# A list scheduler for the queues of the first two weight tiles in an eight-core layer

## The chip, the cores and the metric

The kernel runs on the 8 cores of one Trainium2 chip, with the 16,384 tokens split evenly: each core has 2048 tokens and all the weights. The time of a run is the device time of its slowest core, in microseconds (us). Before the change the median of three runs is 2032.52 us.

## The reference

x is 16,384 tokens by 4096 features; both weight matrices are 4096 by 4096.

```python
xn = layernorm(x)                                   # over the 4096 features, eps 1e-5
s  = einsum('bsk,nk->bsn', xn, W * block_mask)      # a 32x32 block counts if its mask sum > 0
y  = xn @ W_base.T + b_base
z  = einsum('bth,erh->bter', xn, lora_A[active])    # 4 active experts of 16, rank 8
alpha = softmax(log(prior + 1e-12) + logits)        # logits = xn @ router_W.T + router_b, active ones
g  = silu(y + sum over e of alpha_e * SCALING * z_e @ lora_B_e.T)
out = x + s * g
```

## The kernel before

Everything is computed transposed: features lie on the partitions, tokens on the free dimension. A core's tokens form four blocks t of 512 (NT, TB). Each block is held as 32 chunks of 128 features in the bf16 tensor `xn`. The 4096 outputs form 32 tiles i of 128. For each tile and block there are two groups of 32 matmuls (128 x 128 weights, 512 tokens): Y, with the base weights, and S, with the masked weights. `main_group` writes one group (line 437 is its matmul, line 451 the extra lora matmul that closes a Y bank). Y takes its weights from `wb_quarter` (load of 512 KB, cast to bf16 on ScalarE, line 395), S from `wm_mult` (load, multiplication with the block mask on VectorE, line 429). The mask comes from `mk_quarter` (load of the int32 mask, sums over 32 on VectorE, line 404) and `mk_mm` (one matmul and a compare). Weights of a tile live in one of three buffers `wt`. `y_evict` and `s_evict` take the banks: VectorE multiplies by 1/sigma (`rbc`), ScalarE does Silu, GpSimd multiplies (470) and adds the residual (487) and stores.

Block t needs its statistics first. `chunk_pair` (line 323) loads two chunks of x (512 KB), casts them (ScalarE, 329), squares them (even pairs on VectorE, 334; odd pairs on GpSimd from the float32 data, 339), and adds sums (344) and squares (353) by matmuls with ones. `stats_finish` makes mean and 1/sigma and centres the block in place (VectorE, 378). `lora_prep` selects the active rows of lora_A and the router (508, 516) and of lora_B (537). `z_mm` (553) makes z and logits, `alpha_a` and `alpha_b` the softmax weights by small float32 matmuls (568, 612) and small VectorE steps.

All loads go through `load` on SP's queue, into a ring of staging slots of 512 KB: four tiles `stg` and, until block 3 is loaded, eight more that lie in block 3's part of `xn` (`ring["size"]`, 12 and then 4). SP issues them in order, and a load waits until its slot's last reader is done. The `Builder` keeps, for each engine, operations in the order in which the Python code names them. It derives the waits from resources known by name: a slot is `st0` to `st11`, and the tiles `st4`, `st16` and `st128` of `plan_select` are named by their own names too. The order of the first two weight tiles with the four blocks' preparation is written out by hand (lines 627 to 707). After that a loop over i from 1 runs S of tile i, then Y and S of the following tiles, with loads for the next tile between the groups. The three constants are loaded on ScalarE's queue in `plan_consts`.

## Time and profile before

| | us |
|---|---|
| median of 3 runs | 2032.52 |
| profiled execution, its time | 2033.65 |
| its span (core 1, the slowest) | 2032.1 |
| spans of the 8 cores | 2022.6 to 2032.1 |
| PE busy in the span | 1927.2 |
| VectorE, ScalarE, GpSimd busy | 570.8, 313.8, 550.0 |

The profile is of one execution on its slowest core. PE is TensorE's matmuls, DVE is VectorE, ACT is ScalarE, POOL is GpSimd, SP is the engine that issues loads. PEclk or "granted clock" is the share of TensorE's full rate that was granted: 1.00 is 2.4 GHz, 0.50 is 1.2 GHz. Busy time of PE at the lower rate is longer for the same work. Idle time is put down to what ended it (its releaser). Times in the views are from the start of the span.

### The profile page before, as it was taken

The page shows a single profiled execution, that of the slowest core. Times are in us where ns is not written, and L with a number is a line of the kernel's source. Part 1 is how long each engine was busy: PE and PEld are TensorE (multiplying, and loading weights), DVE is VectorE, ACT ScalarE, POOL GpSimd, SP SyncE. Part 2 cuts the span into 40 slices and gives each one's busy share as a digit, 9 for nine tenths or more (in the row PEclk, how much of TensorE's full clock was granted, in tenths as well). Part 3 has the DMA queues.
Part 4 walks back from the last instruction along what each step waited for, and adds up shares of the span by engine and source line. Part 5 has one row for each costly group of instructions (what it writes and reads, how often), then busy time and mean ns, then how long its engine had stood idle before and what let it go on. Part 6 is the DMA issues. An engine that isn't in the chain of part 4 may idle for free.

```text
span 2032.1 us, 23975 instructions; the slowest of 8 cores (2022.6 to 2032.1 us)
## 1 busy us (share of the span) xinstructions
PE 1927.2 (95%) x8876; PEld 861.9 (42%) x8876; DVE 570.8 (28%) x703; ACT 313.8 (15%) x366; POOL 550.0 (27%) x420
## 2 busy tenths in 40 slices
PE   4767888999999999999999999999999999999998
PEld 1232333444444444444444444444444444444443
DVE  3424253222222222222222222222222222222220
ACT  4434311111111111100111111101101111111100
POOL 3304312322222222222222222222322222222222
PEclk9979998999999999999999999999999999999999
DMA  8961436444434555444444445544445444555420
GB/s 253 319 200 54 137 131 219 130 136 162 149 125 152 166 166 166 146 141 130 153 150 132 149 161 166 166 162 146 128 137 162 149 128 151 166 166 166 146 83 26
DMA packets 95028, 308.57 MB, mean 152 GB/s; under 512 B 11584, under 2 KB 11840, under 8 KB 94912
## 3 DMA queue, kind: packets, MB, share of 16 engines
q1 hardware_dynamic: 84240, 273.19, 42.8%
q0 software_dynamic: 10240, 33.56, 4.1%
q8 instruction: 71, 1.16, 0.2%
q14 instruction: 45, 0.37, 0.1%
q10 hardware_dynamic: 432, 0.29, 0.1%
HBM read 273.44 MB, written 33.55 MB: 151 GB/s over the span
## 4 chain that ended last, share of the span: by engine, by line
PE 91%; DMA 3%; DVE 2%; issue 1%; POOL 1%; ACT 1%; ACTq 0%; DVEq 0%; SPq 0%; POOLq 0%
PE pb L437 86%; PE pb L553 1%; PE pb L451 1%; POOL rbc L339 1%; DMA xn<-rt 1%; DMA stg<-x 1%; DVE xn L378 1%; PE pb L353 1%; DMA actv_sb<-actv 0%; DMA stg<-mkp 0%; ACT xn L329 0%; PE pb L344 0%; DVE pooled L404 0%; DVE wt L429 0%; ACT gt L532 0%
## 5 line engine op out<-in xcount | busy, mean ns | idle before, releaser
L437 PE MATMUL pb<-xn,wt 128*128 128x512 bf16 x8192 | 1804.5, 380 | 12.6 <-ACT wt L395 5.5
L437 PEld LDWEIGHTS pb<-xn,wt 128*128 128x128 bf16 x8192 | 799.7, 98 | 988.1 <-issue 39.3
L487 POOL TENSOR_TENSOR xr<-gt,xr 128x512 f32<-128x512 f32 x128 | 253.8, 1983 | 515.0 <-DVE gt L484 515.0
L470 POOL TENSOR_TENSOR gt<-gt,rbc 128x512 f32<-128x512 f32 x128 | 161.9, 1266 | 737.0 <-ACT gt L467 737.0
L464 DVE TENSOR_TENSOR gt<-pb,rbc 128x512 f32<-128x512 f32 x128 | 88.5, 692 | 593.9 <-PE pb L451 593.9
L467 ACT ACTIVATE gt<-gt,cf_sb 128x512 f32<-128x512 f32 x128 | 92.3, 722 | 890.7 <-DVE gt L464 890.6
L484 DVE TENSOR_TENSOR gt<-pb,gt 128x512 f32<-128x512 f32 x128 | 88.2, 689 | 493.4 <-PE pb L437 479.3
L395 ACT CAST wt<-stg 128x1024 bf16<-128x1024 f32 x120 | 123.9, 1033 | 620.1 <-PE pb L437 437.6
L404 DVE TENSOR_REDUCE pooled<-stg 128x32 bf16<-128x1024 int32 x124 | 150.4, 1213 | 30.6 <-DMA stg<-mkp 30.1
L429 DVE TENSOR_TENSOR wt<-stg,msk 128x1024 bf16<-128x1024 f32 x128 | 155.8, 1221 | 0.8 <-DMA stg<-wp 0.6
L490 POOL DMA_DIRECT2D out<-xr x128 | 72.3, 565 | 74.6 <-POOL xr L487 70.8
L416 DVE TENSOR_SCALAR msk<-pb 128x128 bf16<-128x128 f32 x32 | 9.3, 292 | 185.4 <-PE pb L412 185.4
L339 POOL TENSOR_TENSOR rbc<-stg 128x1024 bf16<-128x1024 f32 x17 | 32.9, 1932 | 87.4 <-PE pb L353 67.2
L451 PE MATMUL pb<-zw,lB 128*128 128x512 bf16 x128 | 48.6, 381 | 6.2 <-DVE zw L618 6.2
L344 PE MATMUL pb<-xn,cb_sb 128*128 128x512 bf16 x128 | 41.4, 408 | 13.5 <-ACT xn L329 13.5
L339 POOL TENSOR_TENSOR rbc<-xn 128x1024 bf16<-128x1024 f32 x15 | 29.1, 1938 | 63.7 <-DMA xn<-x 50.3
L334 DVE TENSOR_TENSOR sqb<-xn 128x1024 bf16<-128x1024 bf16 x32 | 27.2, 850 | 64.5 <-ACT xn L329 37.1
L378 DVE TENSOR_TENSOR xn<-xn,nm 128x1024 bf16<-128x1024 bf16 x64 | 40.9, 711 | 0.4
L353 PE MATMUL pb<-rbc,cb_sb 128*128 128x512 bf16 x64 | 20.6, 406 | 17.2 <-POOL rbc L339 17.2
L329 ACT CAST xn<-stg 128x1024 bf16<-128x1024 f32 x33 | 33.5, 1041 | 5.9 <-DMA stg<-x 5.2
L329 ACT CAST xn<-xn 128x1024 bf16<-128x1024 f32 x31 | 31.6, 1042 | 10.8 <-DMA xn<-x 10.6
L553 PE MATMUL pb<-xn,lA 128*36 128x512 bf16 x128 | 30.5, 400 | 0.0
(65 smaller groups left out, 181.8 us busy)
## 6 DMA issues: line engine op xcount, KB each, us to landing
stg<-wp SPq DMA_DIRECT2D x128, 512.0 KB, 4.7
stg<-mkp SPq DMA_DIRECT2D x124, 512.0 KB, 6.9
stg<-wbp SPq DMA_DIRECT2D x120, 512.0 KB, 6.1
xr<-x SPq DMA_DIRECT2D x128, 256.0 KB, 6.6
out<-xr POOLq DMA_DIRECT2D x128, 256.0 KB, 4.3
stg<-x SPq DMA_DIRECT2D x33, 512.0 KB, 6.7
xn<-x SPq DMA_DIRECT2D x31, 512.0 KB, 14.4
xn<-wbp SPq DMA_DIRECT2D x8, 512.0 KB, 17.7
```

What stands on the lines that cost most here:

```text
L339: lambda e, s=sq, v=v: e.tensor_tensor(s, v, v, ALU.mult),
L395: lambda e, v=v, q=q, ws=ws: e.copy(wt[ws][:, q * 1024:(q + 1) * 1024], v),
L404: return e.tensor_reduce(pooled[:, q * 32:(q + 1) * 32], v.rearrange("p (r c) -> p r c", c=32), mybir.AxisListType.X, ALU.add)
L429: return e.tensor_tensor(o, i1, i2, ALU.mult)
L437: return e.matmul(pb[bank][:], wt[ws][:, kc * 128:(kc + 1) * 128], xkc(t, kc), start=(kc == 0), stop=(kc == NK - 1 and lora is None and no ...
L451: return e.matmul(pb[bank][:], lB[:, i * 128:(i + 1) * 128], zw[:, t * TB:(t + 1) * TB], start=False, stop=True)
L464: lambda e: e.tensor_mul(g, pb[bank][:], rb),
L467: lambda e: e.activation(g, g, AF.Silu, bias=b_sb[:, i:i + 1], scale=1.0),
L470: lambda e: e.tensor_tensor(g, g, rb, ALU.mult),
L484: lambda e: e.tensor_mul(g, pb[bank][:], g),
L487: lambda e: e.tensor_tensor(xr[k][:], g, xr[k][:], ALU.add),
L490: lambda e: e.dma_start(out=d_out[i, t], in_=xr[k][:]),
```

## The change

The Python code no longer fixes the order of the operations of the first part. All operations get an estimated length (a table `LEN` by tag, such as 1.04 for a cast of x, 1.63 for a load of 512 KB, 0.216 for a matmul) and a number in program order. `cut_here` marks the end of the first part: Y and S of tile 0, Y of tile 1, and all preparation. Up to there `order` places the operations by list scheduling: at each step it takes, over all engines, the ready operation that can start earliest (the lower number if equal); on engines other than TensorE an earlier-numbered ready operation that could start within 0.15 us goes first. Loads keep the order of a queue of their own (`ask`, `pump`). After the cut, operations stand in program order as before.

The other parts: the slots' resources are called `stg0` to `stg11`. Loads are asked for in an order written once (x of block 0 with the constants behind its fourth load, base weights 0, router and lora_A, x of block 1, base weights 1, lora_B, mask 0, weights 0, x of block 2; then four slots and x of block 3, mask 1, weights 1). Squares of all pairs are on VectorE, from the bf16 chunks. Constants go on SP's queue. `plan_select` comes after the statistics of block 0. z's matmuls take 128 weight columns (`lA` is padded) where they took 36. The buffers `gt` of the first groups are handed out by a table `GI`. The program order of the first part also changed, as the end of the diff shows; the lines that it replaces are 627 to 707 of the kernel above.

```diff
+    def order(self):
+        lists = {e: [] for e in self.ENGS}
+        head = self.all[:self.cut]
+        left, users, end = {}, {}, {}
+        for o in head:
+            ds = {d.n: d for d in o.deps}
+            left[o.n] = len(ds)
+            for d in ds.values():
+                users.setdefault(d.n, []).append(o)
+        clock = {e: 0.0 for e in self.ENGS}
+        dma = 0.0
+        ready = {e: [] for e in self.ENGS}
+        syncq = deque(o for o in head if o.eng == "sync")
+
+        def est(o):
+            t = clock[o.eng]
+            for d in o.deps:
+                lag = 0.0 if d.eng == o.eng else 0.1
+                t = max(t, end[d.n] + lag)
+            return t
+
+        for o in head:
+            if left[o.n] == 0 and o.eng != "sync":
+                ready[o.eng].append(o)
+        done = 0
+        while done < len(head):
+            best = None
+            for e in self.ENGS:
+                cand = ready[e]
+                if e == "sync":
+                    cand = [syncq[0]] if syncq and left[syncq[0].n] == 0 else []
+                for o in cand:
+                    t = est(o)
+                    k = (t, o.n)
+                    if best is None or k < best[0]:
+                        best = (k, o)
+            (t, _), o = best
+            if o.eng == "sync":
+                syncq.popleft()
+            else:
+                near = [p for p in ready[o.eng] if p.n < o.n and est(p) < t + 0.15]
+                if near and o.eng != "tensor":
+                    o = min(near, key=lambda p: p.n)
+                    t = est(o)
+                ready[o.eng].remove(o)
+            clock[o.eng] = t + o.cost
+            if o.inc is not None and o.inc[1] == 16:
+                clock[o.eng] = t + self.COST["sync"]
+                dma = max(dma, t + 0.6) + o.cost
+                end[o.n] = dma + 1.6
+            else:
+                end[o.n] = clock[o.eng]
+                if o.eng == "tensor":
+                    end[o.n] += 0.15
+            lists[o.eng].append(o)
+            done += 1
+            for u in users.get(o.n, ()):
+                left[u.n] -= 1
+                if left[u.n] == 0 and u.eng != "sync":
+                    ready[u.eng].append(u)
+        for o in self.all[self.cut:]:
+            lists[o.eng].append(o)
+        return lists
...
-    def load(src, tag, dt=None, eng="sync"):
-        k = ring["n"] % ring["size"]
-        ring["n"] += 1
-        v = slots[k] if dt is None else slots[k].bitcast(dt)
-        B.op(eng, lambda e, v=v, s=src: e.dma_start(out=v, in_=s),
-             writes=[f"st{k}"], inc=(f"sst{k}", 16), tag=tag)
-        return f"st{k}", v
+    held = set()
+    queue = deque()
+    staged = {}
+
+    def ask(key, src, dt=None):
+        queue.append((key, src, dt))
+
+    def pump():
+        while queue:
+            key, src, dt = queue[0]
+            if key == "four":
+                ring["size"], ring["n"] = 4, 0
+                queue.popleft()
+                continue
+            if key[0] == "c":
+                queue.popleft()
+                B.op("sync", lambda e, d=dt, s=src: e.dma_start(out=d, in_=s),
+                     writes=[key[1]], inc=(f"c_{key[1]}", 16), tag="ld_" + key[1])
+                continue
+            if key[0] == "r":
+                k = (4 * key[1] + key[2]) % 3
+                if f"xr{k}" in held:
+                    return
+                queue.popleft()
+                held.add(f"xr{k}")
+                B.op("sync", lambda e, k=k, s=src: e.dma_start(out=xr[k][:], in_=s),
+                     writes=[f"xr{k}"], inc=(f"sxr{k}", 16), tag="xr%d_%d" % key[1:])
+                continue
+            k = ring["n"] % ring["size"]
+            if k in held:
+                return
+            queue.popleft()
+            ring["n"] += 1
+            held.add(k)
+            v = slots[k] if dt is None else slots[k].bitcast(dt)
+            B.op("sync", lambda e, v=v, s=src: e.dma_start(out=v, in_=s),
+                 writes=[f"stg{k}"], inc=(f"sst{k}", 16), tag="_".join(map(str, key)))
+            staged[key] = (k, v)
...
     def plan_consts():
-        for dst, src, nm_ in [(cf[:], d_cf, "cf"), (cb[:], d_cb, "cb"),
-                              (actv[:], d_act, "act")]:
-            B.op("scalar", lambda e, d=dst, s=src: e.dma_start(out=d, in_=s),
-                 writes=[nm_], inc=(f"c_{nm_}", 16), tag=f"ld_{nm_}")
+        B.op("sync", lambda e: e.dma_start(out=cb[:], in_=d_cb),
+             writes=["cb"], inc=("c_cb", 16), tag="ld_cb")
         B.op("vector", lambda e: e.memset(epsb[:], EPS_LN), writes=["epsb"], tag="eps")
         B.op("vector", lambda e: e.memset(zw[:], 0.0),
              writes=[f"zw{t}" for t in range(NT)], tag="zw0")
         B.op("vector", lambda e: e.memset(selp[:], 0.0), writes=["selp"], tag="sel0")
+        B.op("vector", lambda e: e.memset(lA[:, NK * 36:], 0.0), writes=["lA"], tag="la0")
...
+    def x_ask(t):
+        for j in range(16):
+            ask(("x", t, j), d_x[t][:, j * 1024:(j + 1) * 1024])
+
+    def x_cast(t, j):
+        k, st, v = take("x", t, j)
         dst = xpair(t, j)
         wr = [f"xn{t}_{j}"]
         if t == 3:
-            wr.append(f"st{4 + j // 2}")
+            wr.append(f"stg{4 + j // 2}")
         B.op("scalar", lambda e, d=dst, v=v: e.copy(d, v),
              reads=[st], writes=wr, tag=f"xc{t}j{j}")
+        drop(k)
+
+    def x_stat(t, j):
+        dst = xpair(t, j)
         if j % 2 == 0:
             sq, sqn = sqb[:], "sqb"
-            B.op("vector",
-                 lambda e, s=sq, d=dst: e.tensor_mul(s, d, d),
-                 reads=[f"xn{t}_{j}"], writes=[sqn], tag=f"sqd{t}j{j}")
         else:
             sq, sqn = rbc[:, t * TB:(t + 1) * TB].bitcast(BF16), f"rb{t}"
-            B.op("gpsimd",
-                 lambda e, s=sq, v=v: e.tensor_tensor(s, v, v, ALU.mult),
-                 reads=[st], writes=[sqn], tag=f"sqp{t}j{j}")
+        B.op("vector", lambda e, s=sq, d=dst: e.tensor_mul(s, d, d),
+             reads=[f"xn{t}_{j}"], writes=[sqn], tag=f"sqd{t}j{j}")
         for h in range(2):
             kc = 2 * j + h
             B.op("tensor",
@@ -345,8 +461,8 @@
...
+    GI = {(0, 0): 0, (0, 1): 1, (1, 0): 2, (1, 1): 3, (0, 2): 0, (1, 2): 1,
+          (0, 3): 0, (1, 3): 0}
+
     def y_evict(i, t, bank):
...
+    def z_fn(t, kc):
+        return lambda e: e.matmul(pb[5][:], lA[:, kc * 36:kc * 36 + 128],
+                                  xkc(t, kc), start=(kc == 0), stop=(kc == NK - 1))
...
 
-    def pairs(t, js):
+
+
+    def close(i, t, bank):
+        lora_close(t, i, bank)
+        y_evict(i, t, bank)
+
+    def stats(t, js):
         for j in js:
-            chunk_pair(t, j)
-
+            x_cast(t, j)
+            x_stat(t, j)
+
+    def norm(t):
+        mean_neg(t)
+        variance(t)
+        for j in range(16):
+            centre(t, j)
+            if j == 3:
+                stats_rstd(t)
+
+    def z_alpha(t):
+        z_mm(t)
+        z_evict(t)
+        alpha_a(t)
+        alpha_b(t)
     plan_consts()
+    x_ask(0)
+    queue.insert(4, (("c", "cf"), d_cf, cf[:]))
+    queue.insert(5, (("c", "act"), d_act, actv[:]))
+    for q in range(4):
+        wb_ask(0, q)
+    la_ask()
+    x_ask(1)
+    for q in range(4):
+        wb_ask(1, q)
+    lb_ask()
+    for q in range(4):
+        mk_ask(0, q)
+    for q in range(4):
+        wm_ask(0, q)
+    xr_ask(0, 0)
+    xr_ask(0, 1)
+    x_ask(2)
+    xr_ask(0, 2)
+    queue.append(("four", None, None))
+    x_ask(3)
+    for q in range(4):
+        mk_ask(1, q)
+    for q in range(4):
+        wm_ask(1, q)
+    xr_ask(0, 3)
+    for q in range(4):
+        wb_ask(2, q)
+        mk_ask(2, q)
+    for i in range(1, NN):
+        if i > 1:
+            for t in range(NT):
+                if i + 1 < NN:
+                    wb_ask(i + 1, t)
+                    mk_ask(i + 1, t)
+                if t >= 1:
+                    xr_ask(i, t - 1)
+        else:
+            for t in range(3):
+                xr_ask(1, t)
+        for t in range(NT):
+            if t == 2:
+                xr_ask(i, 3)
+            if i + 1 < NN:
+                wm_ask(i + 1, t)
+    pump()
+    stats(0, range(16))
     plan_select()
+    norm(0)
+    for q in range(4):
+        wb_cast(0, q, 0)
+    rt_cast()
+    for q in range(4):
+        la_select(q)
     main_group(0, 0, 0, "Y0t0", more=True)
+    stats(1, range(16))
+    norm(1)
+    z_alpha(0)
+    for q in range(4):
+        wb_cast(1, q, 2)
+    for q in range(4):
+        lb_cast(q)
+        lb_select(q, 4, 3)
+    for q in range(4):
+        mk_sum(0, q)
     mk_mm(0)
+    z_alpha(1)
+    main_group(1, 0, 1, "Y0t1", more=True)
     main_group(0, 2, 2, "Y1t0", more=True)
+    close(0, 0, 0)
+    close(0, 1, 1)
+    close(1, 0, 2)
+    for q in range(4):
+        wm_mult(0, q, 1)
+    main_group(1, 2, 3, "Y1t1", more=True)
+    close(1, 1, 3)
+    main_group(0, 1, 0, "S0t0")
+    s_evict(0, 0, 0)
+    stats(2, range(16))
+    norm(2)
+    main_group(1, 1, 1, "S0t1")
+    s_evict(0, 1, 1)
+    z_alpha(2)
+    main_group(2, 0, 2, "Y0t2", lora=0)
+    y_evict(0, 2, 2)
+    stats(3, range(16))
+    norm(3)
     main_group(2, 1, 3, "S0t2")
     s_evict(0, 2, 3)
     main_group(2, 2, 0, "Y1t2", lora=1)
     y_evict(1, 2, 0)
+    z_alpha(3)
+    main_group(3, 0, 1, "Y0t3", lora=0, last=True)
+    y_evict(0, 3, 1)
+    for q in range(4):
+        mk_sum(1, q)
+    mk_mm(1)
+    for q in range(4):
+        wm_mult(1, q, 0)
     main_group(3, 1, 2, "S0t3", last=True)
     s_evict(0, 3, 2)
+    for q in range(4):
+        wb_cast(2, q, 1)
+        mk_sum(2, q)
     main_group(3, 2, 3, "Y1t3", lora=1, last=True)
     y_evict(1, 3, 3)
+    B.cut_here()
...
```

## Rows read from the trace of the kernel before

**Rows 1.** Page, the span in 40 slices: busy tenths of PE, then of DMA.

```profile
PE   4767888999999999999999999999999999999998
...
DMA  8961436444434555444444445544445444555420
```

**Rows 2.** Windows, core 1, five stages; busy us (instructions) by engine, PEclk, DMA, GB/s.

```profile
0.00:20.00 20.00, 3.33 (x10) 1.71 (x11) 4.51 (x13) 4.92 (x6) 2.08 (x5) 1.00 0.66 164
20.00:120.00 100.00, 59.53 (x290) 22.69 (x288) 47.11 (x64) 52.29 (x58) 30.62 (x16) 0.86 1.00 316
120.00:190.00 70.00, 58.46 (x249) 25.13 (x250) 18.07 (x33) 24.97 (x30) 18.98 (x14) 0.90 0.20 69
190.00:316.50 126.50, 97.59 (x405) 37.70 (x404) 56.38 (x84) 33.37 (x38) 27.89 (x18) 0.92 0.47 152
316.50:2020.00 1703.50, 1703.50 (x7905) 772.76 (x7905) 444.08 (x509) 198.25 (x236) 467.84 (x365) 1.00 0.45 146
```

**Rows 3.** Waits of PE, 0 to 420 us: us in total, times, longest.

```profile
PE pb L353 <- POOL rbc L339: 17.2, 24, 0.9
...
PE pb L344 <- ACT xn L329: 13.5, 8, 2.9
PE pb L508 <- ACT gt L503: 13.4, 4, 8.5
```

**Rows 4.** Waits of SP's queue, 0 to 320 us: us in total, times, longest.

```profile
SPq L765 <- ACT xn L329: 95.3, 27, 39.8
SPq L765 <- POOL rbc L339: 49.5, 20, 7.5
...
SPq L765 <- DVE st L297: 9.7, 1, 9.7
```

**Rows 5.** Timeline of SP's queue, 0 to 320 us: start, us, loads issued.

```profile
13.54 5.18 SPq L266 DMA_DIRECT2D xn<-x  x8
...
146.05 80.84 SPq L266 DMA_DIRECT2D stg<-x  x13
```

**Rows 6.** Timeline of PE, 300 to 365 us: start, us, what.

```profile
316.47 30.13 PE L437 MATMUL pb<-xn,wt 128*128 128x512 bf16 x128
...
346.66 7.07 PE L437 MATMUL pb<-xn,wt 128*128 128x512 bf16 x32
353.56 0.38 PE L451 MATMUL pb<-zw,lB 128*128 128x512 bf16 x1
```

**Rows 7.** Timeline of ACT, 0 to 130 us: start, us, what, idle before.

```profile
15.07 1.28 ACT L318 ACT_TABLE_LOAD   x1 [15.07 <-DVE pe_sb L316]
...
16.47 3.87 ACT L329 CAST xn<-stg 128x1024 bf16<-128x1024 f32 x4
...
93.11 1.04 ACT L329 CAST xn<-xn 128x1024 bf16<-128x1024 f32 x1 [0.24 <-DMA xn<-x]
```

**Rows 8.** Groups of instructions, 0 to 316.5 us: busy us, mean ns, idle before.

```profile
L378 DVE TENSOR_TENSOR xn<-xn,nm 128x1024 bf16<-128x1024 bf16 x64 | 40.9, 711 | 0.4
...
L339 POOL TENSOR_TENSOR rbc<-xn 128x1024 bf16<-128x1024 f32 x15 | 29.1, 1938 | 63.7 <-DMA xn<-x 50.3 <-PE pb L353 13.4
L334 DVE TENSOR_TENSOR sqb<-xn 128x1024 bf16<-128x1024 bf16 x32 | 27.2, 850 | 64.5 <-ACT xn L329 37.1 <-PE pb L353 27.4
...
L612 PE MATMUL pb<-cf_sb,aex 128*32 128x128 f32 x32 | 4.2, 275 | 0.5 <-DVE msk L416 0.5
...
L568 PE MATMUL pb<-cf_sb,zt 4*128 4x4 f32 x32 | 4.1, 247 | 2.5 <-DVE zt L559 2.5
```

**Rows 9.** Windows of 10 us, columns as in the five stages.

```profile
100.00:110.00 10.00, 1.96 (x48) 1.75 (x48) 6.73 (x12) 5.12 (x7) 0.00 (x0) 0.50 1.00 332
110.00:120.00 10.00, 3.77 (x25) 1.13 (x22) 1.38 (x2) 6.26 (x9) 1.89 (x1) 0.50 0.99 306
...
140.00:150.00 10.00, 9.11 (x46) 4.17 (x44) 1.37 (x2) 0.00 (x0) 1.89 (x1) 1.00 0.36 116
```

More of the change, by code:

```diff
@@ L1 @@
+from collections import deque
 import numpy as np
@@ L94, in op, with _mk @@
-    def op(self, eng, fn, reads=(), writes=(), waits=(), inc=None, tag=""):
+    def _mk(self, eng, fn, deps, inc, tag):
+        cost = self.COST[eng]
+        for c in range(len(tag), 0, -1):
+            if tag[:c] in self.LEN and not tag[c:c + 1].isalpha():
+                cost = self.LEN[tag[:c]]
+                break
+        o = Op(eng, fn, deps, inc, tag, len(self.all), cost)
+        self.all.append(o)
+        return o
+    def op(self, eng, fn, reads=(), writes=(), inc=None, tag="",
+           after=()):
@@ L95, in op @@
         if inc is None and eng in ("vector", "scalar", "gpsimd"):
             inc = (self.ENG_SEM[eng], 1)
-        reads = [self.r(x) if isinstance(x, str) else x for x in reads]
-        writes = [self.r(x) if isinstance(x, str) else x for x in writes]
-        wl = list(waits)
+        reads = [self.r(x) for x in reads]
+        writes = [self.r(x) for x in writes]
+        deps = list(after)
         for rs in reads:
-            if rs.last_w is not None:
-                wl.append(rs.last_w)
+            assert rs.last_w is not None, f"{tag} reads {rs.name}, never written"
+            deps.append(rs.last_w)
@@ L115, in acc_group @@
[L115 to L118 removed]
+        return o
+    def acc_group(self, eng, fns, reads_each, writes, inc=None, tag="",
+                  marks=()):
+        writes = [self.r(x) for x in writes]
+        first = []
         for rs in writes:
             if rs.last_w is not None:
[L121 to L122 removed]
+                first.append(rs.last_w)
+            first.extend(rs.readers)
@@ L123, in acc_group @@
         n = len(fns)
+        o = None
         for j, fn in enumerate(fns):
-            reads = [self.r(x) if isinstance(x, str) else x
-                     for x in reads_each[j]]
-            wl = list(wl0) if j == 0 else []
+            reads = [self.r(x) for x in reads_each[j]]
+            deps = list(first) if j == 0 else [o]
             for rs in reads:
-                if rs.last_w is not None:
-                    wl.append(rs.last_w)
+                assert rs.last_w is not None, f"{tag} reads {rs.name}"
+                deps.append(rs.last_w)
@@ L152, in validate @@
         for e in self.ENGS:
             for o in self.ops[e]:
-                for w in o.waits:
-                    assert w.count is not None, \
-                        f"unresolved wait in {e}:{o.tag} (sem {w.sem})"
+                for d in o.deps:
+                    if e == "tensor" and d.sem == "pe":
+                        continue
+                    o.waits.append((d.sem, d.count))
+    def validate(self):
         ptr = {e: 0 for e in self.ENGS}
@@ L164, in validate @@
             for e in self.ENGS:
-                own = self.ENG_SEM.get(e)
                 while ptr[e] < len(self.ops[e]):
                     o = self.ops[e][ptr[e]]
-                    if any(cnt[w.sem] < w.count for w in o.waits):
+                    if any(cnt[s] < c for s, c in o.waits):
                         break
@@ L408, in mk_quarter @@
         B.op("vector", fred, reads=[st], writes=["pooled"], tag=f"mr{i}q{q}")
+        drop(k)
     def mk_mm(i):
@@ L640, in build_program @@
-    for q in range(4):
-        wb_quarter(1, q, 2)
-    main_group(0, 2, 2, "Y1t0", more=True)
-    pairs(1, range(16))
-    stats_finish(1)
-    lora_prep()
-    xr_load(0, 0)
-    z_mm(0)
-    alpha_a(0)
-    main_group(1, 0, 3, "Y0t1", more=True)
-    pairs(2, range(0, 4))
-    alpha_b(0)
-    z_mm(1)
-    lora_close(0, 0, 0)
-    y_evict(0, 0, 0)
-    lora_close(0, 1, 2)
-    y_evict(1, 0, 2)
-    s_evict(0, 0, 1)
-    alpha_a(1)
-    main_group(1, 1, 0, "S0t1")
-    pairs(2, range(4, 8))
```

438 lines of the change are left out of this document (201 added, 237 removed).

## The prediction

> **What bounds the kernel now.** I read the forty slices first, for where the kernel is not limited by TensorE. A slice is 50.8 us. From the eighth on PE is at 9 tenths and more; in the first seven it is at 4 to 8 [rows 1]. The table by stage makes that sharp [rows 2]. From 316.5 us on PE is busy for the whole of the stretch at granted clock 1.00 (2.4 GHz). Before 316.5 us it is busy 3.3 + 59.5 + 58.5 + 97.6 = 218.9 us of 316.5. I call this first part the head; it ends where the first group of S1 starts, at 316.47 us [rows 6]. The order of all that follows is left as it was, so the change is worth what it takes from the head.
>
> How long must the head be? A group of 32 matmuls takes 353.56 - 346.66 = 6.90 us in the steady part, 0.2156 us a matmul [rows 6]. By the code the head has 12 main groups (384), 256 matmuls of statistics, 128 of z, 8 of the lora_B selection and 8 that close a bank: 784 x 0.2156 = 169.0 us. The float32 matmuls of alpha add 4.1 + 4.2 us [rows 8]. So PE needs about 177 us at full clock. For DMA the head has some 99 loads of 512 KB up to the tile that S1 needs. At the 316 GB/s of the stretch from 20 to 120 us [rows 2], one takes 524,288 B / 316 GB/s = 1.66 us, all of them 164 us. Neither floor is near 316.5, so order is what costs. The DMA share shows it: 1.00 from 20 to 120 us, then 0.20 and 0.47 [rows 2].
>
> The waits of SP say why DMA stops: 95.3 us for the casts of x and 49.5 us for POOL's squares, which free the slots [rows 4]. Thirteen loads took 80.8 us to issue from 146 us on [rows 5]: a cast stands in ACT's program order behind work that waits for a PE group. One wait is a mere name. Ring slot 4 and the selection tile are both the resource "st4", so the fifth load waits 9.7 us for DVE L297 [rows 4], and the next eight start only at 13.54 us [rows 5]. On PE, 24 waits for POOL's squares cost 17.2 us, casts of x 13.5, the lora_A casts 13.4 [rows 3].
>
> **The change part by part.**
>
> *Start.* The slots become "stg", which removes the 9.7 us. Constants go to SP's queue: 0.28 MB, 0.9 us among the loads. The Ln of the prior, whose table load and wait kept the first cast until 16.47 us [rows 7], is planned after the statistics of block 0. Ahead of and with x1 the queue now has x0 16, b0 4, rt and lora_A 5, x1 16 = 41 loads instead of 48: 7 x 1.66 = 11.6 us less. The last x1 cast began at 93.1 us [rows 7]; 93.1 - 11.6 - 9.7 + 0.9 = 72.7. The other way round, 21.8 MB at 316 GB/s is 69 us after a start of about 4 (the first 20 us moved only 164 GB/s [rows 2]): 73. I take 73 (bounds 70 and 78).
>
> *From x1's landing to its first main matmul:* a cast 1.04, a square 0.69 to 0.85 and a centring 0.71 [rows 8], with two small PE steps, the mean and the handovers between: 3.5 us. So 76.5. Until then PE has Y0t0, two blocks' statistics and z0 only, so it is bound by DMA there.
>
> *From 76.5 on.* Left for PE: 11 main groups (352), z1 to z3 (96), statistics of blocks 2 and 3 (128), 8 selections, 8 closings: 592 x 0.2156 = 127.6; alpha 8.3; together 135.9 us. If always some chain is ready, S1 starts at 212.4. The list scheduler takes the earliest ready operation, PE's lower program number first, so chains of different banks are interleaved and a hole in one is filled from another. That needs readiness, checked in order: z1 and Y0t1 follow the centring (4 matmuls, 0.86 us, per centring of 0.71), Y1t0 needs b1 (73 + 6.6 = 80), S0 needs m0 and w0 (73 + 16 x 1.66 = 100), x2 lands at 73 + 33 x 1.66 = 128. PE's own work lasts to 76.5 + 13.8 (z1, Y0t1) = 90, then with Y1t0, Y1t1, the selections and an alpha to 108, then with S0t0, S0t1 and the statistics of block 2 (13.8) to 136. Each is later than the load it needs next (80, 100, 128), so it waits for none of them.
>
> *x3 in four slots.* Its first load takes slot 0, where x2's last pair lies, so DMA has a hole there, some 5 us: landed by 128 + 5 + 27 = 160. Block 3 must be ready when PE has nothing else: 216 less its 27.6 + 2.1 us, so 186, less 3.5, so about 182. The slack is 22 us. At the pace of before (80.8 / 13 = 6.2 us a load [rows 5]) it would land at 227 instead; that is a rival. m1 and w1 are 8 loads behind it, by 175 to 186 with the mask sums between; Y0t3 comes before S0t3 and Y1t3, so their multiplies lie under 14 us of matmuls. The mask matmul of tile 1 shares bank 4 with alpha of block 3, though: 186 + 13.8 (z3 and Y0t3) + about 6 (alpha's 2.1 us on PE and its small VectorE steps, an estimate) = 206, the first multiply 2 us later. That is 8 us before S1 wants it, the thinnest cover here; a later block 3 moves both alike.
>
> *Squares.* POOL loses 32 at 1.9 us, PE the 17.2 us of waits. DVE gains 32, which at 0.69 to 0.85 is 22 to 27 us: from 4.5 + 47.1 + 18.1 + 56.4 = 126 busy [rows 2] to about 150 in 216, 70%. It is not the bound; if its in-order waits show on PE, that is the second case below. ACT has its 115.6 us of before, 54%.
>
> *z with 128 weight columns for 36:* the main matmuls have that shape and run at 0.2156. Nothing.
>
> *What I add.* The scheduler's costs lack the table loads (1.28 us each [rows 7]) and take a load at 1.63 for 1.66, 2 us late by x2; a chain of alpha may keep a closing matmul waiting. And PE comes out of its DMA-bound start perhaps at half clock. I take 4 us for all (bounds 0, and 41 by the share of PE from 190 to 316 us, below). S1 then starts at 216.5, 100 us earlier. The profiled execution took 2033.65 us (span 2032.1 and 1.5 around it), 1.1 above the median 2032.52. 2033.65 - 100 = 1933.6, say 1933 us.
>
> *The clock.* From 100 to 120 us, where PE waited for the lora casts most of the time, the granted clock was 0.50, which is 1.2 GHz; from 140 to 150, after z and main groups that ran on without stops, it was 1.00 [rows 9]. The Trainium skill, "TensorE: Matmul & The Clock Gate", section "HAM oscillation — how this bites in real kernels", has a kernel that waits for DMA between short bursts of matmuls start every burst at half rate. By that rule the fixed interleaved order, with PE stopping at each late load, would run the head at half rate, which is the last rival's 2065 us instead of the sum's 1933. The trace agrees for the stretch from 100 to 120 us. My sum takes PE as busy without such stops from 76.5 on, at 1.00.
>
> **The rivals.**
>
> *PE starved by order.* The queues are fixed from estimates; a DVE or ACT operation put before a late one holds what PE wants. In the trace PE was busy 58.5 of 70 us (0.84) from 120 to 190 and 97.6 of 126.5 (0.77) from 190 to 316 [rows 2], with such waits. 135.9 / 0.84 = 162 puts S1 at 238 (1955 us), / 0.77 = 176 at 253 (1970). Against it: these stretches had program order and one chain at a time. For it: DVE at 70%.
>
> *x3 paced by casts.* Landed at 227 as above, block 3 needs 3.5 + 29.7 us more: S1 at 260, 1977 us. For it: four slots. Against it: casts no longer stand in program order behind PE groups.
>
> *No gain that can be told.* S1 would have to start after 276, with PE filled under 135.9 / 199.5 = 0.68, worse than any long stretch of before.
>
> *Slower, by the clock.* If the granted clock stayed at 0.5 from 76.5 on, the 135.9 us double: S1 at 76.5 + 271.8 = 348, 2065 us, 32 above before. It decides for slower from 316.5 on, that is where the mean clock in PE's work stays under 135.9 / 240 = 0.57. For it: [rows 9] at 100 to 120 us. Against it: the mean was 0.86 to 0.92 in the long stretches of the head [rows 2].
>
> **How the numbers follow.** PE dense from 76.5: 0.62, its own range 1918 (x1 at 70 and no stalls put S1 at 209.4, 1926 us; 8 less if alpha's matmuls, whose rows overlap, fall into holes) to 1950 (17 us of stalls more than the 4). Starved by order or by x3 (1950 to 1992): 0.25. Within 2% of before (1992 to 2073), half clock among them: 0.10. Above: 0.03. About 2% is what a measurement of this kernel can tell from no change. So faster 0.87, same 0.10, slower 0.03. The range takes the first case, less a tail, and most of the second: 1918 to 1968.
>
> **What would show it.** Right: SP issues past the fourth load without the wait for L297; DMA at 1.0 from a few us on to about 125; x1's last cast near 73; PE at 0.95 and more and at clock 1.0 from 77 on; S1t0 near 216; the tail of 1715 us unchanged. Wrong: gaps of PE released by DVE or ACT after 77; clock 0.5 there; x3's last cast after 182; S1 waiting for wt; or a tail that is longer, which would mean that the slots or the queue of the steady part were moved after all.

## Result, and the profile after

The change makes the kernel faster: median 1961.72 us of 4 runs (least 1961.43) beside 2032.5 us for the kernel before. The ratio of the times is 0.965, 95% interval 0.963 to 0.968. The prediction was 1933 us, with a range of 1918 to 1968: the sign and the range held, the likeliest case missed by 28.7 us. The time lies in the span of the rival "PE starved by order" (1950 to 1992), near its 1955, but only in part for that rival's reason, as the part on the prediction shows. The profiled execution has a span of 1959.8 us (core 7, the slowest; the cores lie between 1950.4 and 1959.8).

Some executions of all these kernels are disturbed on one half of the chip: the ratios leave them out, the medians after the change hold them and would fall by at most 0.9 us without them, and in the first and fourth experiments four cores of the profile are left to read, in the eighth one time without an interval.

The page of the kernel after, the span in 40 slices, PE and DMA, to be laid beside [rows 1]:

```profile
PE   6999999999999999999999999999999999999998
...
DMA  9977355444445544444455444444554444455510
```

The seven slices of PE at 4 to 8 tenths have become one. DMA still has its full slices only at the start. Windows of the kernel after, core 7, columns as in [rows 2]:

```profile
20.00:77.00 57.00, 46.02 (x220) 17.19 (x220) 28.41 (x46) 37.01 (x42) 0.00 (x0) 0.88 1.01 324
77.00:130.00 53.00, 50.34 (x230) 21.33 (x229) 34.84 (x60) 31.40 (x39) 4.85 (x4) 1.00 0.91 295
130.00:190.00 60.00, 56.53 (x246) 24.07 (x245) 43.40 (x65) 26.92 (x29) 6.49 (x6) 0.94 0.74 226
190.00:250.00 60.00, 55.55 (x253) 24.83 (x252) 29.08 (x45) 14.14 (x16) 10.33 (x9) 0.97 0.37 122
250.00:1950.00 1700.00, 1700.00 (x7900) 771.55 (x7898) 438.66 (x506) 198.66 (x236) 466.77 (x364) 1.00 0.47 146
```

PE is busy 0.93 to 0.95 from 77 us on, where the prediction wanted 0.95 and more, at a granted clock of 0.94 to 1.00. Where do its waits go? PE's waits in the kernel after, 0 to 400 us (us in total, times, longest), beside [rows 3]:

```profile
PE pb L460 <- ACT xn L445: 16.5, 8, 9.8
PE pb L774 <- DVE aex L766: 5.0, 3, 2.5
PE pb L542 <- DVE pooled L533: 3.2, 1, 3.2
PE pb L469 <- DVE sqb L455: 1.9, 5, 0.7
```

The waits for POOL (17.2 us) and for the lora_A casts (13.4 us) are gone. The first line is mostly the start, before any x is there. New are alpha's second matmuls behind VectorE, and one wait of 3.2 us for `pooled`, the mask sums of tile 2. The end of the head on PE in the kernel after (start, us, what, idle before):

```profile
234.76 7.07 PE L568 MATMUL pb<-xn,wt 128*128 128x512 bf16 x32
245.03 0.27 PE L542 MATMUL pb<-pooled,cb_sb 128*128 128x128 bf16 x1 [3.19 <-DVE pooled L533]
245.09 29.15 PE L568 MATMUL pb<-xn,wt 128*128 128x512 bf16 x128
```

And the same place before, which the prediction did not show; right behind its last line comes the first line of [rows 6]:

```profile
301.85 7.07 PE L437 MATMUL pb<-xn,wt 128*128 128x512 bf16 x32
316.41 0.27 PE L412 MATMUL pb<-pooled,cb_sb 128*128 128x128 bf16 x1 [7.49 <-DVE pooled L404]
```

The first group of S1 (S1t0) started at 301.85 us before, not at 316.47: what starts at 316.47 are the groups behind the mask matmul of tile 2. So the gain is 301.85 - 234.76 = 67.1 us in the head, 7.49 - 3.19 = 4.3 us of that one wait, and 0.9 us in the tail (from the mask matmul to the end 1715.6 before, 1714.7 after), together 72.3, which is the difference of the spans, 2032.1 - 1959.8 (core 1 before, core 7 after, each the slowest).

### The profile page after: what moved, and what is told of

Read it like the earlier page. It is cut to its first block, busy times and chain, and to the rows that moved or that the text cites. A ratio compares the mean times of both kernels' runs of the same rounds, so it can differ in the third digit from the quotient of the medians.

```text
span 1959.8 us, 23961 instructions; the slowest of 8 cores (1950.4 to 1959.8 us)
## 1 busy us (share of the span) xinstructions
PE 1919.5 (98%) x8876; PEld 862.5 (44%) x8876; DVE 582.1 (30%) x736; ACT 316.5 (16%) x368; POOL 490.5 (25%) x388
## 4 chain that ended last, share of the span: by engine, by line
PE 93%; DMA 3%; DVE 1%; ACT 1%; issue 1%; SPq 1%; POOL 0%; DVEq 0%; ACTq 0%; POOLq 0%
PE pb L568 88%; DMA stg<-x 3%; PE pb L582 1%; PE pb L700 1%; PE pb L460 1%; PE pb L469 1%; DMA stg<-mkp 1%; SPq L370 0%; PE pb L774 0%; ACT xn L445 0%; DVE wt L559 0%; DVE pooled L533 0%; DVE sqb L455 0%; DVE lB L692 0%; PE pb L542 0%
## 5 line engine op out<-in xcount | busy, mean ns | idle before, releaser
L568 PE MATMUL pb<-xn,wt 128*128 128x512 bf16 x8192 | 1825.9, 380 | 2.6 <-ACT wt L520 1.7
L559 DVE TENSOR_TENSOR wt<-stg,msk 128x1024 bf16<-128x1024 f32 x124 | 150.6, 1216 | 2.0 <-DMA stg<-wp 1.9
L622 POOL DMA_DIRECT2D out<-xr x128 | 72.3, 565 | 74.6 <-POOL xr L619 70.8
L460 PE MATMUL pb<-xn,cb_sb 128*128 128x512 bf16 x128 | 48.8, 407 | 16.5 <-ACT xn L445 16.5
L700 PE MATMUL pb<-xn,lA 128*128 128x512 bf16 x128 | 48.3, 379 | 0.9 <-DVE xn L487 0.9
L455 DVE TENSOR_TENSOR rbc<-xn 128x1024 bf16<-128x1024 bf16 x32 | 24.1, 753 | 19.0 <-ACT xn L445 10.4
L469 PE MATMUL pb<-sqb,cb_sb 128*128 128x512 bf16 x64 | 24.2, 401 | 2.5 <-DVE sqb L455 1.9
L460 PEld LDWEIGHTS pb<-xn,cb_sb 128*128 128x128 bf16 x128 | 12.1, 100 | 31.6 <-issue 23.1
## 6 DMA issues: line engine op xcount, KB each, us to landing
xr<-x SPq DMA_DIRECT2D x128, 256.0 KB, 5.8
out<-xr POOLq DMA_DIRECT2D x128, 256.0 KB, 4.3
xn<-wbp SPq DMA_DIRECT2D x8, 512.0 KB, 19.2
```

Source lines behind the costliest of these rows:

```text
L460: lambda e, t=t, kc=kc: e.matmul(pb[6][:], ones, xkc(t, kc), start=(kc == 0), stop=(kc == NK - 1)),
L559: return e.tensor_tensor(o, i1, i2, ALU.mult)
L568: return e.matmul(pb[bank][:], wt[ws][:, kc * 128:(kc + 1) * 128], xkc(t, kc), start=(kc == 0), stop=(kc == NK - 1 and lora is None and no ...
L622: lambda e: e.dma_start(out=d_out[i, t], in_=xr[k][:]),
```

## Experiments

My theory after the result: the list order itself is the gain; what is missing to 1933 is (a) the boundary misread above, (b) an order fixed from estimates that run early, so that each engine holds work behind something late, (c) a mask matmul late behind alpha of block 3, (d) small matmuls dearer than I put them. The rivals: that the renamed slots or the squares carry the gain; that x3's hole or its four slots delay the end.

Positions below are means over the eight cores of one profiled execution, in us from the start of the span; "mask 2" is the mask matmul of tile 2, where the tail begins. Kernels 8 and 9 are the same and differ by 2.1 us in both positions, so a difference of some 2 us between two rows shows nothing by itself.

| kernel | median us | ratio to before, 95% | S1t0 | mask 2 |
|---|---|---|---|---|
| before | 2032.5 | 1 | 296.6 | 311.6 |
| after | 1961.72 | 0.9651 [0.9628, 0.9675] | 230.7 | 240.7 |
| 1 slots renamed | 2031.76 | 0.9998 [0.9956, 1.0039] | 294.5 (cores 0 to 3) | 309.8 |
| 2 program order | 2027.85 | 0.9972 [0.9942, 1.0002] | 294.8 | 303.3 |
| 3 odd squares on GpSimd | 1970.44 | 0.9676 [0.9612, 0.9741] | 241.2 | 249.6 |
| 4 estimates | 1961.61 (least) | 0.9636 [0.9537, 0.9735] | 226.3 (cores 0 to 3) | 239.7 |
| 5 mask early | 1957.21 | 0.9628 [0.9606, 0.965] | 232.9 | 239.8 |
| 6 lora_A elsewhere | 1961.17 | 0.9648 [0.9626, 0.967] | 228.1 | 239.0 |
| 7 no hole | 1961.03 | 0.9646 [0.9624, 0.9668] | 231.3 | 241.3 |
| 8 all of 4 to 7 | 1949.31 (one time) | | 225.9 | 232.8 |
| 9 the same again | 1952.37 | 0.9595 [0.958, 0.961] | 228.0 | 234.9 |
| 10 estimates and mask | 1951.96 | 0.9596 [0.9575, 0.9616] | 228.4 | 235.3 |
| 11 as 10, alpha's matmuls twice | 1971.27 | 0.9699 [0.968, 0.9719] | 244.8 | 251.8 |
| 12 z with 36 columns | 1984.76 | 0.9769 [0.9754, 0.9783] | 254.8 | 264.7 |

**1. The name wait alone.** The kernel before with the slots called `stg`.

```diff
-             writes=[f"st{k}"], inc=(f"sst{k}", 16), tag=tag)
+             writes=[f"stg{k}"], inc=(f"sst{k}", 16), tag=tag)
```

> The kernel before with one thing changed: the ring slots are named stg0 to stg11, so that slot 4 no longer shares the name of the selection tile. SP's wait of 9.7 us for L297 goes. If the shared name costs what the sum of the prediction took, block 0 and block 1 come about 9.7 us earlier and the whole falls by 8 to 10 us (ratio 0.995). Rival: the later slots are freed by casts that stand behind PE groups, so that the loads run into the same waits again and the gain is under 3 us (ratio above 0.9985).

No difference that can be told. SP's wait for the selection tile is gone from the profile, and the last cast of x1 begins 5.5 us earlier than before (86.3 for 91.8, cores 0 to 3), but that of x2 only 1.9 us earlier (182.9 for 184.8): later program-order waits absorb the rest of the 9.7 us of [rows 4].

**2. The change without the list scheduler.** All other parts stay; the operations keep program order.

```diff
     def order(self):
         lists = {e: [] for e in self.ENGS}
+        for o in self.all:
+            lists[o.eng].append(o)
+        return lists
```

> The changed kernel with the list scheduler left out: every engine takes its operations in the new program order, the load queue, names, squares and constants stay. If interleaving is what filled PE, the chains of alpha, the centrings and the waits for x2 and x3 stand bare on PE and S1's first group starts at about 265 instead of 234.8: 1990 us. Rival: the load order and the names alone bring the gain, and the time stays under 1970 us.

I had expected some 1990 us; hardly any gain is left. Windows of this kernel, core 2:

```profile
20.00:77.00 57.00, 35.81 (x197) 14.96 (x197) 29.58 (x52) 36.95 (x42) 0.00 (x0) 0.79 1.00 322
77.00:130.00 53.00, 28.73 (x116) 13.23 (x115) 24.78 (x47) 13.48 (x19) 0.00 (x0) 0.69 0.69 216
130.00:190.00 60.00, 58.16 (x257) 25.45 (x255) 33.78 (x45) 22.32 (x25) 11.07 (x7) 0.96 0.39 115
```

The first centring of block 1 starts at 81.1 us in the mean, as early as with the scheduler (82.2), so the loads' order does that; then PE makes 116 matmuls from 77 to 130 us instead of 230, DMA falls to 0.69 and 0.39, and block 2's comes at 178 instead of 144. S1t0 is 64 us later than after the change: beside this program order, the scheduler holds nearly the whole gain. This order was written for the scheduler and not interleaved by hand as the one before; what the other parts would give under an order by hand was not run. The granted clock of 0.79 and 0.69 (means of stretches at 2.4 and at 1.2 GHz) where PE is starved is the behaviour of [rows 9].

**3. Odd squares back on GpSimd.**

```diff
-        B.op("vector", lambda e, s=sq, d=dst: e.tensor_mul(s, d, d),
+        if j % 2 == 0:
+            B.op("vector", lambda e, s=sq, d=dst: e.tensor_mul(s, d, d),
...
+            B.op("gpsimd",
+                 lambda e, s=sq, d=dst: e.tensor_tensor(s, d, d, ALU.mult),
```

> The changed kernel with the squares of the odd pairs on GpSimd again (1.9 us each, from the bf16 chunk), known to the scheduler at 1.9. If moving them was worth the 17 us of PE waits of before, the time goes up by 8 to 17 us (1970 to 1979). Rival: interleaved chains cover the squares, and it stays within 4 us of 1961.7.

8.7 us slower than the change. The intervals overlap, but its four times (1967.5 to 1970.9) lie clear of those after the change (1961.4 to 1961.9), and S1t0 is 10.5 us later. Squares in this kernel, 0 to 240 us (busy us, mean ns, idle before):

```profile
L460 POOL TENSOR_TENSOR rbc<-xn 128x1024 bf16<-128x1024 bf16 x32 | 62.3, 1948 | 103.1 <-ACT xn L445 71.0 <-PE pb L474 30.0 <-PE pb L424 2.1
L456 DVE TENSOR_TENSOR sqb<-xn 128x1024 bf16<-128x1024 bf16 x32 | 36.1, 1128 | 53.1 <-ACT xn L445 31.4 <-PE pb L474 18.2 <-ACT lA L674 3.4
```

And in the kernel after:

```profile
L455 DVE TENSOR_TENSOR sqb<-xn 128x1024 bf16<-128x1024 bf16 x32 | 24.2, 756 | 26.1 <-ACT xn L445 19.1 <-PE pb L469 6.8
L455 DVE TENSOR_TENSOR rbc<-xn 128x1024 bf16<-128x1024 bf16 x32 | 24.1, 753 | 19.0 <-ACT xn L445 10.4 <-PE pb L469 8.6
```

GpSimd needs 1948 ns for a square, and VectorE's own 32 take 1128 in the mean, where the 64 of the change take 756 and 753. These means mix two cases: in this kernel the squares with no GpSimd instruction beside them take 0.68 to 0.69 us each, and the 21 that overlap one for a third of their time or more take 1.36 in the mean. All on VectorE cost 48.3 us of it; half of them cost 36.1 here, so the other half adds 12 us. Against the kernel before (27.2 us [rows 8]) they add 21, near the 22 to 27 of the prediction.

**4. Corrected estimates.** Loads later by 2.5 us and slower to land, the first sixteen at 1.85 us, 1.28 us at each change of the activation table, small matmuls at 0.26 and 0.32 us.

```diff
-        dma = 0.0
+        dma = 2.5
...
+                if kind and kind != table[0]:
+                    table[0] = kind
+                    cost += 1.28
```

> The changed kernel with corrected estimates in the scheduler: first load 2.5 us later, landing 3.0 instead of 1.6 us behind the transfer, loads of block 0 1.85, 1.28 us for a change of activation table, float32 matmuls of alpha 0.26 and 0.32. The plan's end moves from 211.6 to 221.6 us for the first part. Theory 'wrong order': part of the 23 us by which the trace runs behind its plan comes from operations put before late ones, and S1's first group comes 5 to 10 us earlier than 234.8 (1952 to 1957 us). Rival 'long steps': the order was as good as any, the late steps are on the path in either order, and the time stays within 3 us of 1961.7.

On cores 0 to 3 S1t0 comes 4.4 us earlier (226.3 for 230.7), but mask 2 only 1.3 (239.7 for 241.0): the mask wait takes it back. The time does not move by what can be told (1961.61 and 1961.68 for 1961.43 to 1961.88), which taken alone is the rival of the expectation.

**5. The mask of tile 1 ahead of alpha of block 3.**

```diff
+    for q in range(4):
+        mk_sum(1, q)
+    mk_mm(1)
     z_alpha(3)
     main_group(3, 0, 1, "Y0t3", lora=0, last=True)
     y_evict(0, 3, 1)
-    for q in range(4):
-        mk_sum(1, q)
-    mk_mm(1)
     for q in range(4):
         wm_mult(1, q, 0)
```

> The changed kernel with the mask sums and mask matmul of tile 1 put ahead of block 3's alpha in the program, so that bank 4 no longer holds them back: the plan has the mask at 182 instead of 198 us. If that bank holds w1 in the four slots and so delays the next mask, the weights are multiplied some 15 us earlier, the next mask's matmul follows the first S1 group without the 3.2 us wait, S1 itself does not move, and the time falls by 3 to 4 us (ratio about 0.002 under that of the changed kernel, 1958). Rival: loads of mask 2 are slow by themselves, and the wait and the time stay.

SP's queue in the kernel after shows why it matters (start, us, loads):

```profile
134.73 32.15 SPq L370 DMA_DIRECT2D stg<-x  x16
...
178.74 8.99 SPq L370 DMA_DIRECT2D stg<-wp  x4
187.88 0.33 SPq L360 DMA_DIRECT2D xr<-x  x1
224.65 0.33 SPq L370 DMA_DIRECT2D stg<-wbp  x1
```

The weights of tile 1 sit in all four slots from 188 to 224 us, because their multiplies wait for the mask matmul, which shares bank 4 with alpha of block 3; no load for tile 2 can start. With the mask moved, its matmul runs at 196.6 instead of 218.6 and mask 2 stands right behind S1t0. S1t0 itself is 2.2 us later, so the mean span falls by 1.8 us only, the time by 4.5, with an interval that overlaps the change's.

**6 and 7. lora_A's casts in space of their own; x2's last pair in slot 4, so that x3's first load finds slot 0 free.**

```diff
-        d = gt[q % 2][:].bitcast(BF16)
+        d = lB[:, q * 1024:(q + 1) * 1024]
```

```diff
+            if t == 2 and j == 15:
+                queue.append(("skip", None, None))
```

> The changed kernel with the casts of lora_A written to four quarters of lB's space instead of two buffers, so that the third cast no longer waits 4.2 us on ACT for the selection matmuls with the first casts of x1 behind it. Theory 'wrong order': x1's statistics and the centring of block 1 come 3 to 4 us earlier (79 to 80 instead of 83) and S1 with them: 1958 us. Rival 'long steps': PE is filled from 55 us on anyway, the centring of block 1 moves by under 1.5 us and the time by under 2.

> The changed kernel with x2's last pair in slot 4, so that x3's first load finds slot 0 free and the hole of some 6 us in the loads goes. If x3 is on the path, S1 comes 4 to 6 us earlier (1956 us). If it has the slack of the prediction (PE has other work), x3's casts end some 4 us earlier and S1 and the time stay within 2 us.

ACT's timeline in the kernel after has both places (start, us, what, idle before):

```profile
52.27 1.05 ACT L646 CAST gt<-xn 128x1024 bf16<-128x1024 f32 x1 [4.21 <-PE pb L568]
...
78.91 0.58 ACT L724 COPY zt<-pb 32x512 f32<-32x512 f32 x1 [2.88 <-PE pb L700]
79.39 1.04 ACT L445 CAST xn<-xn 128x1024 bf16<-128x1024 f32 x1
...
140.97 1.05 ACT L445 CAST xn<-stg 128x1024 bf16<-128x1024 f32 x1 [6.31 <-DMA stg<-x]
```

Without the 4.21 us wait, the first centring of block 1 starts at 79.0 instead of 82.2 and S1t0 comes 2.6 us earlier, but mask 2 only 1.7, and the time does not change by what can be told. The 6.31 us hole costs nothing: without it the last cast of x3 begins only 1.4 us earlier (169.1 for 170.5, means), the first centring of block 3 starts no earlier (187.6 for 186.7), and the time is the same. So this run tests 1.4 us of slack; kernels 9 and 10 below test more of it.

**8, 9 and 10. Combinations.** 8 and 9 are one kernel, with the edits of 4 to 7; 10 has those of 4 and 5, and with the mask its multiplications (`wm_mult`) stand ahead of alpha too.

```diff
# 9, beside the kernel of 10
+            if t == 2 and j == 15:
+                queue.append(("skip", None, None))
...
+        d = lB[:, q * 1024:(q + 1) * 1024]
```

> The changed kernel with the corrected estimates, the early mask, the lora_A casts in lB's space and x2's last pair in slot 4 together. If the late steps add up on one path, S1 starts at 222 to 225 and the next mask waits no more: 1944 to 1950 us. If the order has slack for them, only the two that showed by themselves count (estimates 4 us at S1, mask 3 us): 1954 us. With the sum of the prediction, corrected for its end (S1 at 216.5, no mask wait), it would be 1940.

> The four changes together once more (corrected estimates, mask of tile 1 ahead of alpha of block 3, lora_A casts into the space of lB, last pair of x2 in slot 4), timed in more rounds. The first S1-free group, S1t0, starts at a mean of 226 us over the cores, 4.7 us earlier than after the change, and the mask matmul of tile 2 directly behind it at 233 instead of 241; the tail is 1714 us. So 8 to 9 us below the change: 1952 us (span 1946), ratio to before 0.960. If the mask wait only hid another wait of the same size, the mask matmul stands at 238 or later and the time is 1957 us, as with the mask change alone.

> Corrected estimates and the mask of tile 1 ahead of alpha of block 3, without the other two changes. If the stale estimates were what held S1t0 back and the mask wait only swallowed their gain, S1t0 starts at 226 to 227 and the mask matmul of tile 2 right behind it at 233 to 234: 1952 to 1954 us, nearly all of the four changes' gain. If instead the lora_A casts carry the gain of the four, S1t0 stays at 229 or later and the time is 1956 to 1957 us, as with the mask change alone.

8 gave 1949.31 us in one time; 9 gave 1952.37 and 10 gave 1951.96, the latter two with intervals clear of the change's: some 10 us faster than the change. So the estimates and the mask together give what neither is shown to give alone (4.5 us the mask, none that can be told the estimates), and 6 and 7 add nothing that can be told; the intervals of 5 and 10 still touch. Of the 10 us the mean span gives 6.4 (1955.0 to 1948.6); the rest is that the slowest core lies nearer to the others, which are 3.4 us apart in 10 and 9.4 after the change. The last cast of x3 begins 4.6 us earlier in 9 than in 10 (166.6 for 171.2) and S1t0 only 0.4: that is the slack of x3. The end of the head of 10 on PE, core 2:

```profile
229.88 7.07 PE L577 MATMUL pb<-xn,wt 128*128 128x512 bf16 x32
236.78 0.22 PE L551 MATMUL pb<-pooled,cb_sb 128*128 128x128 bf16 x1
236.84 8.37 PE L577 MATMUL pb<-xn,wt 128*128 128x512 bf16 x38
```

No wait is left at the mask matmul. S1t0 at 228.0 and 228.4 missed the expected 226 to 227 by a microsecond or more; the times were as expected.

**11. What alpha's matmuls cost.** Kernel 10 with each of alpha's small float32 matmuls issued twice, so that the results are the same. A set is 32 of them in the code and 64 in the trace, which shows each as two.

```diff
-        for b in range(4):
+        for n, b in enumerate((0, 1, 2, 3) * 2):
```

The same edit stands in `alpha_b`.

> The kernel with corrected estimates and the early mask, with each of alpha's small float32 matmuls issued twice (32 more of 4x4, 32 more of 128x128). It is to give the price of one set in the dense stretch, where there is hardly a hole to put it into. If a set costs its 8.3 us of the prediction's sum (4.1 + 4.2), S1t0 and the time move by 8: 1960 us. If the rest of the dense stretch that my sum lacks lies in these matmuls and in what each does to its neighbours, a set costs 11 us or more: 1963 us or later. If they fall into holes of PE, the time moves by under 2 us and the missing 10 us of the dense stretch lie elsewhere, in waits.

19.3 us more, above even the dearest case. What one of them takes from its neighbours shows already in the kernel after:

```profile
213.24 0.38 PE L730 MATMUL pb<-cf_sb,zt 4*128 4x4 f32 x2
213.55 0.39 PE L568 MATMUL pb<-xn,wt 128*128 128x512 bf16 x1
213.87 0.38 PE L730 MATMUL pb<-cf_sb,zt 4*128 4x4 f32 x2
```

Such a pair and a main matmul take 0.63 us, where a main matmul among others takes 0.2156. Windows of core 7, the fastest of kernel 11:

```profile
77.00:130.00 53.00, 52.01 (x240) 23.00 (x239) 33.79 (x57) 30.69 (x38) 4.34 (x3) 1.00 0.91 292
130.00:190.00 60.00, 58.73 (x270) 26.09 (x269) 42.34 (x64) 26.63 (x29) 7.36 (x6) 1.00 0.73 232
190.00:235.00 45.00, 45.00 (x211) 20.38 (x209) 26.45 (x41) 12.27 (x14) 5.39 (x4) 1.00 0.35 111
```

and of core 2, the slowest:

```profile
77.00:130.00 53.00, 51.67 (x215) 22.68 (x219) 32.74 (x56) 28.37 (x35) 3.07 (x2) 0.90 0.86 271
130.00:190.00 60.00, 58.50 (x259) 25.96 (x265) 37.49 (x58) 29.01 (x32) 6.84 (x6) 0.97 0.73 243
190.00:235.00 45.00, 44.41 (x191) 20.25 (x193) 30.29 (x46) 8.50 (x11) 5.92 (x4) 0.92 0.22 71
```

Core 7 keeps the clock at 1.00, as it had in kernel 10, and its mask 2 moves from 234.5 to 245.4: 10.9 us for a set at 2.4 GHz, where my sum had 8.3. Core 2, at 1.00 in kernel 10 too, moves from 236.8 to 256.0, 19.2 us. The clock it lost takes (1 - 0.90) x 53 + (1 - 0.97) x 60 + (1 - 0.92) x 45 = 5.3 + 1.8 + 3.6 = 10.7 us of that, an estimate by the windows, and leaves 8.5 for the set. On all eight cores the same subtraction leaves 8 to 14 us, 10.5 in the mean. PE is busy nearly all that time; what it did before the clock fell were alpha's small matmuls, a pair in the trace between every two main ones.

**12. z with 36 columns in the changed kernel.**

```diff
-        return lambda e: e.matmul(pb[5][:], lA[:, kc * 36:kc * 36 + 128],
+        return lambda e: e.matmul(pb[5][0:36, :], lA[:, kc * 36:kc * 36 + 36],
```

> The changed kernel with z's matmuls at 36 weight columns, as before the change, and the bank's 36 rows alone. The prediction has the padding to 128 columns at nothing: the time is that of the change within 1 us, 1961 us, ratio 0.965, and a z matmul between two main matmuls takes 0.2156 us either way. If 36 columns were cheaper, z's 128 matmuls would be shorter and S1t0 earlier than 230.7 in the mean; if a change of the number of columns between neighbours cost something (the reason one might pad), S1t0 is later, by up to 0.1 us for each of some 200 neighbours, 20 us, which is 1981 us.

23.0 us slower than the change. PE of this kernel, core 7, where z alternates with a Y group:

```profile
217.88 0.39 PE L568 MATMUL pb<-xn,wt 128*128 128x512 bf16 x1
218.19 0.39 PE L700 MATMUL pb<-xn,lA 128*36 128x512 bf16 x1
218.52 0.39 PE L568 MATMUL pb<-xn,wt 128*128 128x512 bf16 x1
218.84 0.39 PE L700 MATMUL pb<-xn,lA 128*36 128x512 bf16 x1
```

and of the kernel after:

```profile
205.80 0.38 PE L700 MATMUL pb<-xn,lA 128*128 128x512 bf16 x1
206.02 0.38 PE L568 MATMUL pb<-xn,wt 128*128 128x512 bf16 x1
206.24 0.38 PE L700 MATMUL pb<-xn,lA 128*128 128x512 bf16 x1
```

In the kernel before, z's matmuls of 36 columns stood in a row, 32 of them in the time of a main group:

```profile
269.77 7.08 PE L553 MATMUL pb<-xn,lA 128*36 128x512 bf16 x32
```

So it is not the 36 columns that cost, but the alternation: with 36 columns beside 128 one matmul starts every 0.32 us, with 128 beside 128 every 0.216. Both the z matmul and its neighbour pay 0.107 us; 256 x 0.107 = 27 us if all of z alternated, and S1t0 is 24.1 us later. The busy share hides it: from 212 to 222 us PE is busy all 10.00 us at clock 1.00 and makes 32 matmuls, the kernel after makes 48 in such a stretch (198 to 208). The Trainium skill, "TensorEngine Tiling (Array Packing)", section "Key Properties", says that a change of the tiling mode drains TensorE. Whether 36 weight columns beside 128 are such a change no run here shows, nor what happens inside; the trace shows only that each matmul of the alternation pays 0.107 us.

## Why the prediction was right and wrong

The mechanism was right: a list order keeps PE filled. What failed is the sum for S1: its end was put at the wrong instruction, three of its terms (the landing and cast of x1, "alpha 8.3" and "4 us for all") were too small, and the wait for mask 2 stood at nothing.

- *What bounds the kernel now*: right that order is the cost, and that the tail stays. Wrong in the boundary. "It ends where the first group of S1 starts, at 316.47 us [rows 6]" puts the end behind S1t0 and the mask wait, while the 784 matmuls of the sum stop ahead of S1t0. The sum should have set 216.5 against 301.85: 85.4 us, and 7.5 more if the mask wait goes, which gives 1940.8 us. That is 7.1 of the 28.7 us missed.
- *The wait for mask 2*, thus unseen, is 3.2 us of it. The "thinnest cover" named bank 4 without this price: I looked at whether w1 is in time for S1 (it was, the last multiplication ended 6 us before S1t0), not at the loads queued behind w1's slots. Experiment 5 confirms the mechanism: the wait is gone on all cores.
- *S1t0 at 234.8 for 216.5* is the remaining 18.3. Its first part, 7.6 us, is the *Start* and *from x1's landing* steps: z1's first matmul came at 84.1, not 76.5. By the trace the last pair of x1 landed at 76.9, inside the bounds of 70 and 78 but not at 73; its cast stood behind z0's copy, which waited for PE, and began at 79.4. Experiment 6 shows that 3.2 us of this hang on lora_A's casts waiting for PE.

```profile
84.08 0.38 PE L700 MATMUL pb<-xn,lA 128*128 128x512 bf16 x1 [0.67 <-DVE xn L487]
...
167.25 1.04 ACT L445 CAST xn<-stg 128x1024 bf16<-128x1024 f32 x1 [0.78 <-DMA stg<-x]
168.20 0.21 ACT L751 ACTIVATE et<-lt 128x16 f32<-128x16 f32 x1
...
169.72 0.60 PE L774 MATMUL pb<-cf_sb,aex 128*32 128x128 f32 x2 [2.52 <-DVE aex L766]
```

- The second part, 10.7 us, lies *from 76.5 on*: 150.7 us for 135.9 + 4. "Alpha 8.3" was mis-sized: the busy time of its matmuls leaves out what they take from their neighbours, and by experiment 11 one more set costs some 10.5 us at full clock. The "4 us for all" was too little: PE is idle for 6.5 us in all (5.0 of them where alpha waits for VectorE), and the granted clock of 0.69 from 170 to 180 us cost 3. The check of readiness "waits for none of them" tested loads against PE and left out the small VectorE and ACT steps of alpha, which an order fixed by estimates puts behind other work: in the lines above alpha's exponential on ACT (L751) stands behind a cast of x3 that waits for its load, and PE's next matmul of alpha waits 2.52 us. By the scheduler's own estimates the end of the head comes at 211.6, near my 212.4: the sum repeated its optimism. In the trace ACT is 4.6 us behind that plan at the first cast, 10 at z0's copy, 18 at x3's last cast. Correcting the estimates gains 4.4 us of S1t0 (experiment 4, and 4.5 from 5 to 10).
- *PE starved by order*: its 1955 came near in part by luck, because it counts from the same wrong boundary: S1 at 238 set against 301.85 gives 1970, and 1962 if the mask wait goes. Its mechanism is there in experiments 4, 6 and 10, but smaller than its share of 0.84: 135.9 us in 150.7 are 0.90.
- *x3 in four slots*: right that it does not matter; its last cast began at 172.5, later than 160 (its sixteen loads were issued 2.1 us apart, not 1.66) but before 182, and kernels 9 and 10 show 4.6 us of slack. The rival *x3 paced by casts* fell.
- *Squares*: right in sign; some 9 us (experiment 3) and VectorE at 143 us of the first 250, not the bound.
- *z with 128 columns: "Nothing"*: right against the kernel before, where z's 32 matmuls stood in a row, but the edit is what makes alternating free: 23 us (experiment 12).
- *Start*: the 9.7 us of the name wait are worth nothing by themselves (experiment 1).
- *The clock*: the rule of the Trainium skill that the prediction weighed, "TensorE: Matmul & The Clock Gate", section "HAM oscillation — how this bites in real kernels" (a kernel that stops for its data between short bursts starts them at half rate), agrees with the order with stops (0.69 in experiment 2); after the change the clock was 0.94 to 1.00 from 77 us on, as the sum took it, but for 3 us.

Of the 150.7 us some 3 us spread over many matmuls remain unassigned (150.7 - 127.6 - 10.5 - 6.5 - 3); I did not separate them.

## What to carry to other kernels

A list scheduler for in-order queues gave most of its gain here with estimates that ended the head 23 us early (211.6 for 234.8). For the rest, compare its planned times with the trace of one run, correct the largest errors, and look at what sits in the last slots, because a gain ahead of a wait for something else is swallowed until that wait goes too. When chains alternate on TensorE, try giving all their matmuls the same number of weight columns, as 128 for 36 here, and price small odd-shaped matmuls by issuing them twice, not by their busy time. Mark the end of a stretch by the same instruction on both sides of a subtraction.

## What the runs showed of the hardware

- Alternating between 36 and 128 weight columns cost 0.107 us a matmul, at busy share 1.00 and clock 1.00; 32 matmuls of 36 columns in a row cost nothing extra (7.08 us).
- One more set of alpha's float32 matmuls between main ones (64 in the trace) cost 10.9 us on the core whose clock stayed at 1.00, and up to 10.7 more, by estimate, on cores whose granted clock fell (0.90 to 0.97 over 45 to 60 us).
- Sixteen loads of 512 KB through four slots were issued over 32.15 us, 2.1 from one to the next, where the stretch at full DMA share takes 1.66.
- VectorE's squares took 0.68 to 0.69 us with no GpSimd instruction beside them and 1.36 in the mean beside one (experiment 3).
